# Expert numbers in registers: one offset per tile instead of sixteen expert numbers at a time

## The edit

The route writes three tables of offsets, the expert's number times 128 (rows of W1, columns of b2), times K * 128 (columns of W2) and times K (columns of b1). K is the hidden size over 128: 4 and 2. Each engine loads one register per tile, two tiles ahead (SyncE: its own tile), and uses it as it is; on TensorE the load stands between the hidden product of tile m and the projection of tile m - 1, the place in which every sixteenth tile had the load of a window before.

```diff
-        self.expert = work("expert", [P, len(chunks), NT], I32)
+        self.offset = work("offset", [P, len(chunks), 3, NT], I32)
...
+    def sizes(layer):
+        return P, layer.K * D, layer.K
...
-        dve.tensor_scalar(self.expert[:, chunk.number, 0:NT], self.expert_f[:, 0:NT], float(E - 1), None, ALU.min
-                          ).then_inc(self.expert_done, 1)
+        for place, size in enumerate(self.sizes(chunk.layer)):
+            op = dve.tensor_scalar(self.offset[:, chunk.number, place, 0:NT], self.expert_f[:, 0:NT], float(E - 1),
+                                   float(size), ALU.min, ALU.mult)
+        op.then_inc(self.expert_done, 1)
...
-    def load_experts(self, engine, eng, chunk, m):
-        if m == 0:
-            eng.wait_ge(self.route.expert_done, chunk.number + 1)
-        self.windows[engine, chunk.number, m] = self.nc.values_load_multi_w_load_instructions(
-            self.route.expert[0:1, chunk.number, m:min(m + 16, chunk.NT)], engines=(engine,), min_val=0,
-            max_val=chunk.layer.E - 1, ...)[1]
-    def load_ahead(self, engine, eng, chunk, m):
-        if m % 16 == 0 and m < chunk.NT:
-            self.load_experts(engine, eng, chunk, m)
+    def load_offset(self, engine, eng, place, chunk, m):
+        if m >= chunk.NT:
+            return
+        if m == 0:
+            eng.wait_ge(self.route.expert_done, chunk.number + 1)
+        self.offset[engine, chunk.base + m] = self.nc.values_load_multi_w_load_instructions(
+            self.route.offset[0:1, chunk.number, place, m:m + 1], engines=(engine,), min_val=0,
+            max_val=(chunk.layer.E - 1) * self.route.sizes(chunk.layer)[place], ...)[1][0]
...
-                           layer.W2[:, bass.ds(e * (layer.K * D) + k * D, D)], start=(k == 0),
+                           layer.W2[:, k * D:][:, bass.ds(column, D)], start=(k == 0),
...
-            self.load_ahead(mybir.EngineType.PE, pe, chunk, m + 2)
+            self.load_offset(mybir.EngineType.PE, pe, 1, chunk, m + 2)
...
-            sp.dma_start(self.W1[:, w, 0:layer.F], layer.W1[bass.ds(e * P, P), :]).then_inc(self.W1_in[w], 16)
+            sp.dma_start(self.W1[:, w, 0:layer.F], layer.W1[bass.ds(row, P), :]).then_inc(self.W1_in[w], 16)
...
-                                        bias=layer.b1[:, bass.ds(e * layer.K + k, 1)])
+                                        bias=layer.b1[:, k:][:, bass.ds(column, 1)])
...
-                                  layer.b2[:, bass.ds(e * D, D)], ALU.add).then_inc(self.y_done, 1)
+                                  layer.b2[:, bass.ds(column, D)], ALU.add).then_inc(self.y_done, 1)
```

More of the change, by code:

```diff
@@ L687, in __init__ @@
         self.links = 0
+    @staticmethod
+    def sizes(layer):
+        return P, layer.K * D, layer.K
     def scalar(self, act, chunk, due):
@@ L870, in __init__ @@
         self.y_done = sem("e_y_done")
-        self.windows = {}
+        self.offset = {}
         self.bank_read = [None, None]
@@ L885, in __init__ @@
         self.last_of = [max(n for n, (load, _) in enumerate(self.place) if load == k) for k in range(q)]
-    def load_experts(self, engine, eng, chunk, m):
+    def load_offset(self, engine, eng, place, chunk, m):
+        if m >= chunk.NT:
+            return
         if m == 0:
             eng.wait_ge(self.route.expert_done, chunk.number + 1)
-        self.windows[engine, chunk.number, m] = self.nc.values_load_multi_w_load_instructions(
-            self.route.expert[0:1, chunk.number, m:min(m + 16, chunk.NT)], engines=(engine,), min_val=0,
-            max_val=chunk.layer.E - 1,
-            skip_runtime_bounds_check_because="the route clamps every expert to 0 .. E - 1")[1]
-    def load_ahead(self, engine, eng, chunk, m):
-        if m % 16 == 0 and m < chunk.NT:
-            self.load_experts(engine, eng, chunk, m)
-    def expert_of(self, engine, chunk, m):
-        return self.windows[engine, chunk.number, m // 16 * 16][m % 16]
+        self.offset[engine, chunk.base + m] = self.nc.values_load_multi_w_load_instructions(
+            self.route.offset[0:1, chunk.number, place, m:m + 1], engines=(engine,), min_val=0,
+            max_val=(chunk.layer.E - 1) * self.route.sizes(chunk.layer)[place],
+            skip_runtime_bounds_check_because="the route clamps every expert to 0 .. E - 1")[1][0]
     def row(self, n):
@@ L956, in tensor_hidden, with tensor_project @@
         mm.then_inc(self.hid_summed, 1)
-    def tensor_project(self, pe, layer, n, e):
+    def tensor_project(self, pe, layer, n, column):
         pe.wait_ge(self.hidT_done, n + 1)
@@ L978, in tensor @@
                 self.tensor_hidden(pe, layer, base + m)
-            self.load_ahead(mybir.EngineType.PE, pe, chunk, m + 2)
+            self.load_offset(mybir.EngineType.PE, pe, 1, chunk, m + 2)
             if m >= 1:
-                e = self.expert_of(mybir.EngineType.PE, chunk, m - 1)
-                self.tensor_project(pe, layer, base + m - 1, e)
+                self.tensor_project(pe, layer, base + m - 1, self.offset[mybir.EngineType.PE, base + m - 1])
             if m + 2 < NT:
@@ L992, in sync_W1 @@
             yield clock[max(0, m - self.W1_RING + 2.5)]
-            self.load_ahead(mybir.EngineType.SP, sp, chunk, m)
-            e = self.expert_of(mybir.EngineType.SP, chunk, m)
+            self.load_offset(mybir.EngineType.SP, sp, 0, chunk, m)
+            row = self.offset[mybir.EngineType.SP, n]
             if n >= self.W1_RING:
                 sp.wait_ge(self.hid_summed, n - self.W1_RING + 1)
-            sp.dma_start(self.W1[:, w, 0:layer.F], layer.W1[bass.ds(e * P, P), :]).then_inc(self.W1_in[w], 16)
+            sp.dma_start(self.W1[:, w, 0:layer.F], layer.W1[bass.ds(row, P), :]).then_inc(self.W1_in[w], 16)
     def copy_xT(self, eng, copy, n):
@@ L1010, in scalar @@
                 act.wait_ge(layer.experts_in[1], 16)
-            self.load_ahead(mybir.EngineType.Activation, act, chunk, m + 2)
+            self.load_offset(mybir.EngineType.Activation, act, 2, chunk, m + 2)
             if m >= 0:
                 n = base + m
-                e = self.expert_of(mybir.EngineType.Activation, chunk, m)
+                column = self.offset[mybir.EngineType.Activation, n]
                 act.wait_ge(self.hid_summed, n + 1)
@@ L1031, in vector @@
                 dve.wait_ge(layer.experts_in[2], 16)
-            self.load_ahead(mybir.EngineType.DVE, dve, chunk, m + 2)
+            self.load_offset(mybir.EngineType.DVE, dve, 0, chunk, m + 2)
             if m >= 1:
                 n = base + m - 1
-                e = self.expert_of(mybir.EngineType.DVE, chunk, m - 1)
+                column = self.offset[mybir.EngineType.DVE, n]
                 dve.wait_ge(self.y_summed, n + 1)
```

## The program it belongs to

```python
x = x + gnn0(layernorm(x), adj)          # (32, 256, 128) tokens
x = x + ffn0(layernorm(x))               # 8 experts, hidden 512, exact gelu
x = x + gnn1(layernorm(x), adj)
x = x + ffn1(layernorm(x))               # 16 experts, hidden 256, relu, and a layernorm
# ffn, per token: the two experts with the largest gate logits, weighted by a softmax over the two
h = act(xf @ W1[e] + b1[e])
out = out + w_dense[:, e:e + 1] * (h @ W2[e] + b2[e])
```

## Where the time went without the edit

| what | value |
|---|---|
| time, median of 3 | 1224.2 us (1220.61 to 1226.51) |
| the profiled execution, its time | 1222.14 us |
| the profiled execution, its span | 1220.4 us |
| PE busy (matmul) | 955.8 us, 78% |
| DVE, ACT, POOL busy | 686.1, 670.9, 640.6 us |
| chain that ended last | PE 61%, issue 15%, DVE 9%, ACT 5%, POOL 5% |
| granted TensorE clock, mean | 0.915 of full speed |

### Its profile

The page is one execution under the profiler, slowest core; times in us unless marked ns, Lnnn a source line. Parts: engine busy times, 40 slices in busy tenths (PEclk is TensorE's granted clock), DMA queues, the critical chain, the costliest instruction groups (busy, mean ns, idle before and its releaser), DMA issues.

```text
span 1220.4 us, 26744 instructions
## 1 busy us (share of the span) xinstructions
PE 955.8 (78%) x6619; PEld 850.0 (70%) x6619; DVE 686.1 (56%) x2834; ACT 670.9 (55%) x2081; POOL 640.6 (52%) x665
## 2 busy tenths in 40 slices
PE   3999999989989998766659889677888786767810
PEld 2899887778989987545458789676777675656610
DVE  3777887735212446777776522156767532556655
ACT  1555555546545557566665445366777554655612
POOL 2323258766774263573113777454301676677675
PEclk9999999979989999688988899898999998988965
DMA  4665345157867673221125677565433675777722
GB/s 107 242 218 197 86 132 147 46 179 227 236 206 213 190 214 106 60 59 46 53 61 147 198 225 228 143 197 139 134 107 93 192 223 172 202 194 214 217 80 63
DMA packets 216242, 189.03 MB, mean 155 GB/s; under 512 B 32288, under 2 KB 184864, under 8 KB 215968
## 3 DMA queue, kind: packets, MB, share of 16 engines
q1 hardware_dynamic: 199712, 153.75, 43.3%
q0 software_dynamic: 16384, 33.59, 9.4%
HBM read 130.82 MB, written 56.43 MB: 153 GB/s over the span
## 4 chain that ended last, share of the span: by engine, by line
PE 61%; issue 15%; DVE 9%; ACT 5%; POOL 5%; DMA 2%; ACTq 0%; SPq 0%; DVEq 0%; POOLq 0%
PE bank L962 21%; PE bank L954 17%; PE bank L944 3%; PE bank L393 3%; POOL l_y L1564 3%; PE bank L446 2%; PE bank L1334 2%; PE bank L414 1%; DVE a_hid L503 1%; POOL a_powers L377 1%; ACT c_e L1402 1%; PE bank L202 1%; PE bank L1351 1%; PE bank L1326 1%; PE bank L211 1%
## 5 line engine op out<-in xcount | busy, mean ns | idle before, releaser
L954 PE MATMUL bank<-e_xT,e_W 128*128 128x128 f32 x1944 | 290.7, 287 | 13.3 <-issue 10.4
L954 PEld LDWEIGHTS bank<-e_xT,e_W 128*128 128x128 f32 x1944 | 260.9, 203 | 17.7 <-issue 12.7
L1019 ACT ACTIVATE e_hidT<-bank,b_b 128x128 f32<-128x128 f32 x596 | 169.9, 368 | 143.7 <-PE bank L954 129.5
L962 PE MATMUL bank<-b_W,e_hidT 128*128 x1192 | 175.6, 292 | 16.4 <-issue 14.2
L962 PE MATMUL bank<-d_W,e_hidT 128*128 x752 | 135.7, 306 | 49.5 <-issue 32.2
L962 PEld LDWEIGHTS bank<-b_W,e_hidT 128*128 128x128 f32 x1192 | 149.8, 197 | 27.6 <-issue 20.0
L962 PEld LDWEIGHTS bank<-d_W,e_hidT 128*128 128x128 f32 x752 | 104.5, 200 | 75.7 <-issue 74.9
L1040 DVE TENSOR_TENSOR e_y<-bank,b_b 128x128 f32<-128x128 f32 x149 | 43.3, 290 | 201.1 <-PE bank L962 199.3
L1019 ACT ACTIVATE e_hidT<-bank,d_b 128x128 f32<-128x128 f32 x376 | 117.1, 364 | 70.4 <-PE bank L954 47.8
L1059 POOL DMA_INDIRECT x_rows<-kept,d_slot x128 | 125.3, 979 | 53.6 <-issue 38.4
L1564 POOL DMA_INDIRECT l_y<-y_rows,d_slot x128 | 125.8, 983 | 37.3 <-issue 34.8
(11 more groups left out here) (175 smaller groups left out, 1836.0 us busy)
## 6 DMA issues: line engine op xcount, KB each, us to landing
e_W<-in_L_ffn_W SPq DMA_DIRECT2D x149, 256.0 KB
e_W<-in_L_ffn_w SPq DMA_DIRECT2D x188, 128.0 KB
e_x<-x_rows SPq DMA_DIRECT2D x165, 128.0 KB
y_rows<-e_y SPq DMA_DIRECT2D x165, 128.0 KB
x_rows<-kept SPq DMA_DIRECT2D x22, 512.0 KB, 4.6
a_adj<-in_adj SPq DMA_DIRECT2D x32, 256.0 KB, 2.9
c_adj<-in_adj SPq DMA_DIRECT2D x32, 256.0 KB, 2.8
xs<-in_x SPq DMA_DIRECT2D x32, 128.0 KB
```

Source lines behind the costliest of these rows:

```text
L954: mm = pe.matmul(self.hidT_ps[n % 2][:, P * k:P * k + P], self.W1[:, w, P * k:P * k + P], self.xT[:, n % 2], start=True, stop=True)
L962: mm = pe.matmul(self.tile_ps[n % 2][:, 256:256 + D], self.hidT[:, n % 2, P * k:P * k + P], layer.W2[:, bass.ds(e * (layer.K * D) + k * D, ...
L1019: op = act.activation(self.hidT[:, n % 2, P * k:P * k + P], self.hidT_ps[n % 2][:, P * k:P * k + P], ACT.Gelu if layer.gelu else ACT.Relu, ...
```

## Timing with the edit

Run time went down by 4.3%.

The changed kernel takes 1170.98 us (1167.87 to 1175.41, 4 runs) against 1224.07 us in the same session: a ratio of 0.9571, 95% interval 0.9532 to 0.961.

The account below looks back on a forecast made before the run. TensorE was taken to bound the stretches of expert tiles: 60 us gross less 26 for single loads and 2 for VectorE is 32 us net, some 26 off 1224.2. Forecast 1198 us, between 1172 and 1224.

Parts of the forecast that it names:

- The stops go: TensorE's stops every sixteenth tile for a register window, and the half clock behind some, would go: 60 us gross.
- the projection's idle time: Of 46.3 us idle on issue at the projection (line 962), about 31 us are window loads and would go.
- windows at the start of a chunk: Register windows loaded at a chunk's start would give about 20 us more, of which a single register keeps little.
- the clock: TensorE's projection runs at half clock behind some stops; winning it back behind perhaps seven gives about 12 us.
- The single load shows in the second layer: The 0.23 us load hides in the first layer but adds 0.14 us on up to 188 second-layer tiles, 26 us.
- the first layer's line: TensorE's stops of about 3.1 us for 16 registers and 1.02 for 7: 0.23 us each, almost no fixed part.
- The two register operations that go: At each second-layer projection two register operations of 46 ns go, lowering the exposed load to 0.14 us.
- The tables cost VectorE 2 us beside the path: Two more short VectorE instructions per chunk cost 2 us at most, mostly beside the path.
- Part of the gain is lost where other engines end last: Where ScalarE, the gathers or attention's chain end last, part of the 32 us net is lost, leaving some 26 us.
- The other side: A single load costs 0.5 us, unhidden on nearly all second-layer tiles: 77 us, about 1240 us; slower by over 0.5%: 0.11.

## Looking back

### Why the prediction was right or wrong

The direction was right, the size was half of what was measured: 26 us forecast, 53 us measured. The missing half is one term of the sum, 26 us for the single loads. Without it the same sum gives 52 us.

**The main cause.** Every sixteenth tile, each of four engines loaded 16 registers in one instruction, and TensorE mostly stood idle for 3 to 4 us behind it, as did ScalarE (up to 4.0 us). SyncE's own stop was not measured. One register per tile does the same loads in pieces so short that they hide behind products already issued. With the window size alone changed from 16 to 1, and expert numbers, multiplications and single table left as they were, the kernel took 1172.3 us against 1222.9 us of the kernel before: the whole gain.

**The stops go, about 60 us gross: right.** The forecast took 31 us from the projection's idle time, 20 us from windows at the start of a chunk and 12 us from the clock, 63 us in all, which it put at 60. Idle time on issue fell by 30.1 us ahead of the projection and by 17.4 us ahead of the hidden product and the transpose, and TensorE's busy time by 16.0 us at the same instruction count (clock 0.915 to 0.934): 63.5 us. How much of the last is the clock's alone was not taken apart by a run.

**The single load shows in the second layer, 0.14 us on 188 tiles, 26 us: wrong, and this is the step that failed.** The measured price is nil: the gap ahead of the projection was 0.16 us before and is 0.15 us with a load in it, at a pitch of 1.41 to 1.42 us both times. The forecast took an idle gap of 0.16 us on issue for a sign that the sequencer had no slack left, so that whatever was added would come on top. It had slack. With 4 registers per tile in place of 1 on TensorE the kernel took 1215.6 us, 45 us more for 969 more registers, 0.05 us each, while with 7 it took 1367.9 us, 0.17 us for each of the 906 that this adds. The first register lies on the flat part of that curve. The trace of the kernel before already held it: a window of 7 stopped TensorE for 1.02 us and one of 16 for 3.1 us in the first layer, a line that meets zero at about 2.5 registers and not at none. The second layer had the same line, 1.15 us for 7 and 3.40 us for 16, which meets zero at about 2.4. The forecast used the first layer's line for the price of a register, let the single load hide there, and left the hidden part out for the second. What the 0.15 us gap itself is made of, no run here shows; neither the load nor the multiplication makes it.

**The two register operations that go: wrong as well, and without effect.** The forecast had the 46 ns operations of the second layer vanish with the multiplication. The count is 972 in both kernels, one per 128x128 product, whether or not there is a multiplication in the address. The kernel that kept its multiplications was within 1.4 us of the one without.

**The tables cost VectorE 2 us beside the path: right.** VectorE has 14 more instructions. It was busy for 690.5 us with the three tables and for 689.0 us in the kernel with one table and single loads, 1.5 us less, and the time of the two kernels differs by 1.4 us, within their spread.

**Part of the gain is lost where other engines end last: right in kind, and it took about 9 us where 6 were set aside.** The stages of expert tiles gave 29.9 and 20.7 us, and the tail behind the last projection stayed at 56 us. Of what came back, 6.7 us are waits for transfers (W1 and the tiles of x) at the start of chunks, mostly in the second layer.

**What the forecast did not see.** It reckoned with TensorE's own stops only, which gave the right gross sum by luck, for a reason that it didn't state: the four engines' windows stood at the same tile, one in the shadow of the other. With windows of 16 on TensorE alone the kernel took 1224.4 us; with them on ScalarE, VectorE and SyncE and not on TensorE, 1222.5 us; with all of them 1222.9 us. So the stops are paid once and not added up, and with TensorE alone loading singly nothing is gained: the idle time moves from "issue" to waits for the copy of xT (12.2 us before, 37.8 us then), for the bank that VectorE empties (2.8 and 10.3 us) and for W1 (none and 9.2 us). Which of the three other engines is enough to bring the price back, no run here shows.

**The other side, a fixed cost of 0.5 us per load unhidden on most tiles, 1240 us: not seen.** No fixed part shows at all.

The Trainium skill, in "Runtime: NRT & Kernel Launch", section "Instruction fetch mechanics", gives about 200 ns per register for loads into the sequencer's registers, bulk ones too. Those are loads from HBM; the registers here come from SBUF, and the two sizes of window differ by (3.1 - 1.0) / 9 = 0.23 us each, which is near it. In "TensorE: Matmul & The Clock Gate", section "Architectural detail: the array is 16× 32×32, not 1× 128×128", it states an engine queue of 64 instructions for TensorE and of 8 for ScalarE and VectorE. A short load does hide here, but not by much: 2.5 registers at 0.23 us are 0.6 us, an estimate, and a tile has 17 matmul instructions in 2.02 us. Much less than 64 instructions of work, then, stood ahead of a load here; how deep the queue is, no run here shows.

### What to carry to other kernels

A load of many registers in one instruction stopped TensorE for about 0.23 us per register beyond the first two or three. Spread over the tiles that use them, the same loads cost nothing as long as each hides behind work already issued (here 1 register per tile showed no cost, 4 cost 45 us and 7 cost 197 us in all). Change all the engines that take part in the tile at once: a stop that stood on several engines was paid once, and it stayed when TensorE alone had it as well as when the three others had it. And a small gap on "issue" in a steady loop doesn't mean that its sequencer is full: compare two sizes of the same stop, and see where the line through them meets zero.

### What the runs showed of the hardware that was not expected

- A single register load on TensorE, between two products of a loop with a pitch of 1.41 us, added nothing to the pitch (1.42 us before).
- A 128x128 product whose address comes from a register had one register operation of about 46 ns with it, with or without a multiplication by a constant in the address (972 for 972 products in both kernels).
- Three unused copies of a load were absent from the built program (28010 instructions with and without them), while a load that takes 4 registers, of which one is used, was not cut down to one: that kernel took 1215.6 us, against 1171.6 us with the unused copies.
- Windows on TensorE, on the three other engines, and on all four cost the same within 2 us (1224.4, 1222.5 and 1222.9 us), against 1171 us with none.
